# Embedding bags by one-hot counting on eight cores: VectorE makes the high one-hots ahead of the low ones

### What is the reference?

```python
def _mlp(x, w1, b1, w2, b2):
    h = jax.nn.relu(x @ w1.T + b1)
    return jax.nn.relu(h @ w2.T + b2)
dense_x = _mlp(dense_features, d_w1, d_b1, d_w2, d_b2)
pooled = jax.vmap(lambda tbl, idx: jnp.take(tbl, idx, axis=0).sum(axis=1))(emb_tables, sparse_features)
B = dense_features.shape[0]
emb_x = jnp.transpose(pooled, (1, 0, 2)).reshape(B, -1)
features = jnp.concatenate([dense_x, emb_x], axis=1)
logits = _mlp(features, o_w1, o_b1, o_w2, o_b2)
```

### What was edited?

In VectorE's loop over rounds, round r made the low one-hots of round r+1 first and the high one-hots of round r after them. Now it makes the high one-hots of round r first, and the low ones of round r+1 after them. The wait ahead of both, the splitting of table planes behind both, the buffers and every instruction's shape stay as they were; round 0 keeps its order, and a table's low digits (`split_low`) are still made ahead of their first use.

```diff
                 if r >= HOTS:
                     dve.wait_ge(slot_filled, ROUND_CHUNKS * (r - HOTS + 1))
-                if 0 < r < NS * ROUNDS - 1:
-                    low_one_hots(r + 1)
+                high_one_hots(r)
                 if ahead:
                     split_low(t + 1)
-                high_one_hots(r)
                 if not cast_round(r):
                     weight_second(r)
-                if r == 0:
-                    low_one_hots(1)
+                if r < NS * ROUNDS - 1:
+                    low_one_hots(r + 1)
                 while pieces < SPLIT_PIECES and piece_due(split_piece(pieces)) < ROUND_CHUNKS * (r + 1):
                     take_rest(pieces)
                     pieces += 1
```

### Where does the old version spend its time?

The page is one execution under the profiler, slowest core; times in us unless marked ns, Lnnn a source line. Parts: engine busy times, 40 slices in busy tenths (PEclk is TensorE's granted clock), DMA queues, the critical chain, the costliest instruction groups (busy, mean ns, idle before and its releaser), DMA issues.

```text
span 665.8 us, 15516 instructions; the slowest of 8 cores (654.7 to 665.8 us)
## 1 busy us (share of the span) xinstructions
PE 591.4 (89%) x5936; PEld 487.0 (73%) x5936; DVE 597.2 (90%) x376; ACT 587.2 (88%) x445; POOL 528.1 (79%) x303
## 2 busy tenths in 40 slices
PE   1879788899899899999999998998999999989987
PEld 1658667687687786886777876876867877867866
DVE  8899868999999998999998999999989999999933
ACT  3898779999989998999989999999989999999950
POOL 8899997988777988988877888888888898898110
PEclk9979879999999998999999999999999999999989
DMA  7175777687778697687779687777768877877720
GB/s 215 32 181 149 188 165 184 184 222 206 189 175 217 169 243 178 166 230 204 192 185 235 179 205 191 208 206 183 226 165 204 227 178 194 223 189 183 214 71 14
DMA packets 65305, 122.66 MB, mean 184 GB/s; under 512 B 33063, under 2 KB 34961, under 8 KB 65234
## 3 DMA queue, kind: packets, MB, share of 16 engines
q1 hardware_dynamic: 29778, 85.70, 43.0%
q0 software_dynamic: 33648, 34.28, 26.2%
q10 hardware_dynamic: 1808, 1.71, 0.9%
HBM read 94.04 MB, written 0.00 MB: 141 GB/s over the span
## 4 chain that ended last, share of the span: by engine, by line
PE 49%; DVE 18%; issue 13%; ACT 8%; POOL 6%; DMA 5%; DVEq 0%; POOLq 0%; ACTq 0%
PE acc L493 19%; PE slots L471 12%; PE acc L498 11%; DVE hot_high L695 10%; ACT counts L649 7%; PE hidden L540 6%; DVE hot_low L695 4%; POOL bag_part L434 4%; DMA bag_part<-tables,bag_idx_sb 3%; DVE planes L725 2%; DMA hot_low<-hot_low 2%; POOL hot_low L443 1%; DVE planes L738 1%; PE turned L525 1%; DVE low L685 1%
## 5 line engine op out<-in xcount | busy, mean ns | idle before, releaser
L649 ACT ACTIVATE counts<-slots 128x1568 fp32r<-128x1568 uint8 x384 | 542.6, 1495 | 52.4 <-PE slots L471 51.8
L434 POOL DMA_INDIRECT bag_part<-tables,bag_idx_sb x200 | 460.9, 2305 | 54.4 <-issue 51.3
L493 PE MATMUL acc<-counts,planes 128*128 128x256 f32 x2030 | 317.6, 298 | 8.6 <-DVE planes L738 6.5
L493 PEld LDWEIGHTS acc<-counts,planes 128*128 128x128 f32 x2030 | 264.6, 192 | 13.1 <-issue 13.0
L471 PE MATMUL slots<-hot_low,hot_high 115*128 115x98 bf16 x3072 | 212.6, 212 | 60.8 <-ACT counts L649 31.5
L471 PEld LDWEIGHTS slots<-hot_low,hot_high 115*128 115x128 bf16 x3072 | 160.7, 99 | 129.6 <-issue 118.5
L695 DVE TENSOR_TENSOR hot_high<-iota,high 114x4096 f16<-114x4096 uint16 x96 | 219.3, 2285 | 0.0
L695 DVE TENSOR_TENSOR hot_low<-iota,low 114x3136 f16<-114x3136 uint16 x96 | 172.0, 1793 | 27.3 <-PE slots L471 26.6
L738 DVE TENSOR_TENSOR planes<-raw,planes 128x1792 fp32r<-128x1792 f32 (+1 forms) x73 | 147.0, 2013 | 17.7 <-ACT planes L619 12.7
L443 POOL DMA_DIRECT2D hot_low<-hot_low x88 | 82.2, 934 | 43.2 <-DVE hot_low L695 41.6
L498 PE MATMUL acc<-counts,raw 128*64 128x256 f32 x644 | 90.5, 391 | 0.0
(11 more groups left out here) (37 smaller groups left out, 53.8 us busy)
## 6 DMA issues: line engine op xcount, KB each, us to landing
raw<-tables SPq DMA_DIRECT2D x168, 448.0 KB, 5.5
hot_low<-hot_low POOLq DMA_DIRECT2D x88, 306.2 KB
w<-ow_counted SPq DMA_DIRECT2D x24, 256.0 KB
bag_part<-tables,bag_idx_sb POOLq DMA_INDIRECT x200, 5.9
idx<-pair_idx SPq DMA_DIRECT2D x12, 114.0 KB
raw<-dw_t ACTq DMA_DIRECT2D x1, 1024.0 KB, 8.2
w<-dense_t ACTq DMA_DIRECT2D x1, 512.0 KB, 4.0
w<-ow_gathered SPq DMA_DIRECT2D x4, 128.0 KB
```

The source lines that it names most:

```text
L434: pool.indirect_dma_start(bag_part[:, i, j * D:(j + 1) * D], None, all_rows, bass.IndirectOffsetOnAxis(ap=bag_idx[:, n:n + 1], axis=0), co ...
L493: mm = pe.matmul(acc[:, 0:NB], planes[:, split % RING, first + r, :, :].rearrange("p s d -> p (s d)").bitcast(F32R), counted_row(t, a, r). ...
L649: act.activation(stored(t, k).bitcast(F32R).rearrange("p a r (i s) -> p a r i s", s=2), src, ACT.Copy) \
```

### What were the times without the change?

| what | us |
|---|---|
| time before, median of 3 runs (663.03 to 666.1) | 665.8 |
| the profiled execution, its own time | 667.62 |
| its span, slowest core (core 3 of 654.7 to 665.8) | 665.8 |
| TensorE matmul busy | 591.4 (89%) |
| VectorE busy | 597.2 (90%) |
| ScalarE busy | 587.2 (88%) |
| GpSimd busy | 528.1 (79%) |

### What did the forecast say?

The prediction took three engines as near their limits, with TensorE waiting at a round's first chunk for high one-hots and converted low ones. A loss of 18 us less 7.8 us of gain gave about 10 us more: 676 us, range 656 to 700.

### What happened to the run time?

New time over old: 1.040, so slower.

| what | before, us | after, us |
|---|---|---|
| median (4 runs each) | 665.95 | 692.5 |
| lowest to highest | 663.03 to 668.46 | 690.52 to 694.37 |
| span of the profiled core | 665.8 (core 3) | 688.9 (core 5) |
| mean granted TensorE clock of that core | 0.981 | 0.965 |

The ratio after to before is 1.040, with a 95% interval of 1.0348 to 1.0452: 26.6 us slower.

What follows compares the result with a forecast made beforehand.

Steps and rivals of the forecast that it cites:

- High one-hots 1.79 us earlier take away 7.8 us of waits, "and little more": At a round's first chunk, TensorE's 17 short waits for high one-hots go: 7.8 us gained, as ScalarE and VectorE stay loaded.
- Both ends move against the conversion, by 2.28 and 1.79 us, and 5.4 us are left: Between a round's low and high one-hots, time for the conversion's issue and landing shrinks from 9.4 to 5.4 us.
- A conversion issued 0.56 us after the low ones, and 7.69 us in landing, so that it ends last in many rounds: On GpSimd's DMA: issue delay 0.56 us, one landing of 7.69 us; conversion expected to end last in many rounds.
- GpSimd's gathers, in order ahead of the conversion, make it later still: In GpSimd's in-order queue, gathers ahead of the converting DMA were expected to delay it further; no separate size given.
- about 0.8 us in each of some 22 tables, 18 us: Estimated loss from the later conversion: about 0.8 us in each of some 22 tables, 18 us in all.
- About 10 us in all, 676 us: Whole kernel: 18 us of loss less 7.8 us of gain, about 10 us more; slower by over 0.5% had chance 0.63.
- The other side, about 658 us: Slack where VectorE waits for TensorE's slots; most conversions land in some 4 us; about 658 us; faster by over 0.5%: 0.24.

### Why the prediction had the side right and the size wrong

The main cause of the 26.6 us: the change makes each round's low one-hots later against the round that needs them, and with them the DMA that converts them. GpSimd issues that DMA in order behind its gathers, and in seven of the ten rounds where it has three gathers to issue instead of two, a backlog begins that makes it issue the next conversions up to 6.3 us late. In the order of before there was time to hide this: the shortest time from the low one-hots to TensorE's arrival at their round was 9.0 us (from round 14 on), and in the changed order it is 6.25 us. TensorE's wait for the conversion grew from 6.4 to 43.7 us. With the gathers spread evenly, two to a round and a third only where gathers are short, the backlog stays small (3.8 us at most from round 14 on), and the changed order took 660.0 us, the old order 665.2 us.

- **High one-hots 1.79 us earlier take away 7.8 us of waits, "and little more".** The waits went (none is left), but the term was too small. With the conversion left out in both orders the new order took 643.0 us against 659.0, so there it is worth 16.0 us, about twice the term. The list of waits is not a bound: in the old order TensorE was held up some 0.3 to 0.6 us by the high one-hots about once to a table, and in the new one the table's period shrank by 0.55 us, 25.4 to 24.85; VectorE's own idle time ahead of its one-hots for TensorE's slots fell as well, from 23.7 to 13.7 us. How the 16 us divide between these was not separated. The two kernels with evenly spread gathers, which do convert, point to much the same size: the new order took about 5 us less with 12.9 us more of waits for the conversion (18.8 against 5.9), a gain of some 18 us, an estimate that adds the two.
- **Both ends move against the conversion, by 2.28 and 1.79 us, and 5.4 us are left.** As the distance from the low to the high one-hots of a round this held: a quiet round shows 5.55 us. As the time that the conversion has, it was the wrong measure. In the changed order TensorE never came upon high one-hots that were not ready; in that quiet round it arrived 4.86 us after them, so the conversion had 10.4 us, and in the tightest rounds 6.25 us. That a later conversion alone makes a loss was shown with the old order kept and only the conversion held back until the high one-hots made after the low ones were done too: 699.3 us, and 46.6 us of waits for it.
- **A conversion issued 0.56 us after the low ones, and 7.69 us in landing, so that it ends last in many rounds.** It did not. In the kernel after, issue to landing is 3.7 us at the least, 4.7 in the middle and 8.0 at most (the 59 of the 88 conversions whose landing the trace has), so the one conversion taken from the chain was a slow one. In a quiet round 0.58 us to the issue and 4.7 us to the landing make 5.3 us, within even the tightest 6.25. TensorE waited for the conversion in 19 of the 88 rounds that have one, and not in the quiet ones. The conversion taken from the chain held the sign of what was to come: it was issued 5.3 us after its low one-hots, behind a round with three gathers.
- **GpSimd's gathers, in order ahead of the conversion, make it later still.** This was named and given no term, and it was the main cause. It is here that the sum failed: "about 0.8 us in each of some 22 tables, 18 us" spreads evenly what comes in bursts. All but the first of the 19 waits stand behind rounds with a third gather: those behind one of them (round 32) are 1.34, 1.18 and 2.22 us, those behind another (round 80) 1.38, 1.05 and 3.79 us. Seven such groups make 34.5 us, and one wait of 9.3 us at the start, when GpSimd has just issued its first 19 gathers, makes 43.7; the kernel before had 5.9 us of waits in that stretch. Behind the other three rounds with a third gather (24, 48 and 72, where gathers are short) TensorE did not wait.
- **About 10 us in all, 676 us.** The net was 26.6 us. Taking back the 16.0 us of gain, the loss is some 43 us, an estimate that adds the two: about what TensorE's records show, 37.3 us more of waits for the conversion and 4.3 us more of busy time. Both terms were too small by about a factor of two, and the difference of the two by more.
- **The other side, about 658 us.** The changed order comes near it once GpSimd's backlog is small, 660.0 us, but in part by luck: a gain larger than 7.8 us and waits for the conversion that are still 18.8 us meet there. With no conversion at all it took 643.0 us.

The 4.3 us more of busy time go with a lower TensorE clock; no run separates the two. After 2.2 us of idleness in six TensorE ran four microseconds at 0.57 of full speed, the same happened behind the last wait of each of the seven groups, and the core's mean granted clock went from 0.981 to 0.965. The Trainium skill, TensorE: Matmul & The Clock Gate, section "What's actually happening", says that the throttled half rate is the default and activity releases it; the trace agrees, with a clock that falls behind a wait and is back at 1.00 in the next stretch of full work.

The conversion stands in the same queue as the gathers. The Trainium skill, DMA: Bandwidth & Descriptors, section "SWDGE vs HWDGE vs iDMA", says that a DMA that changes the data type can only be issued through GpSimd's software descriptors. All 88 conversions are on GpSimd's queue here (`POOL L443`), and whether another engine could issue them was not tried.

### What carries over to other kernels?

Before an intermediate product is made later, count its lead (the time from when it is ready to when it is needed) in the worst round of whoever handles it next, not in a quiet one: the engine that issues its DMA may be a round behind (6.3 us here), and the lead is what hides that. Count it to the moment when the consumer arrives, not to when its other input is ready. Work that an in-order engine gets on the average (17 pieces in 8 rounds) is not work that it gets evenly; a round with one piece more than fits can delay the next three or four. A reordering that loses may be a gain that another queue takes back: here the same order with the gathers spread evenly was 0.9% faster than the kernel before (0.7 to 1.1%), with 3 of 200 gathers left out, which alone changed nothing.

### What did the runs show of the hardware that was not expected?

- Issuing the same conversion took GpSimd 0.59 us in most quiet rounds and about 1.2 to 2.15 us in backlogged ones, and a gather took between 1.4 and 3.6 us. In the kernel after, the backlog lasted longer than before: the third and fourth conversions behind a third gather came 6.3 and 4.0 us late, where they had come 3.3 and 0.9 us late (rounds 56 to 59). What lengthens these issues was not tested.
- The 306 KB conversions landed in 3.7 to 8.0 us, 4.7 in the middle (59 of the 88, kernel after), while tables and gathers were moving.
- TensorE's clock fell to half speed behind waits of 2.2 to 3.8 us in the middle of otherwise full work, in all seven places where it waited that long for the conversion after the start; what decides it was not tested.
